# A state-space mixer on one core: twelve of its 64 weighings by C move from VectorE to GpSimd

## The chip, the core and the metric

The kernel runs on one core of a Trainium2 chip as a single launch. The core has five engines with queues of their own: TensorE (PE, matrix products into PSUM), VectorE (DVE), ScalarE (ACT), GpSimd (POOL) and SyncE (SP, which here issues DMAs). They meet only through semaphores. The metric is the device time of one execution in microseconds; before the change it is 974.49 us, the median of 3 runs from 973.16 to 974.83.

## The reference

Two layers act on x of 2 sequences, 1024 tokens each, 128 channels. The first is an attention with 16 heads and a mixture of 8 experts, the second a state-space mixer and a small coupled net; after each of the four parts comes a layer norm of x plus the part. The change touches the mixer alone:

```
xi, res = split(x @ W_in)                      # 256 channels each
u = silu(conv4(xi) + conv_b)
delta_r, Bm, Cm = split(u @ W_x)               # 8, 16 and 16 columns
delta = softplus(delta_r @ W_dt + b_dt)
A = -exp(A_log)                                # 256 channels x 16 states
h[t] = exp(delta[t] * A) * h[t-1] + delta[t] * Bm[t] * u[t]     # for each of the 16 states n
y[t] = sum over n of h[t, :, n] * Cm[t, n]
out = ((y + u * D) * silu(res)) @ W_out
```

## The kernel before

Channels lie on partitions and tokens on the free axis. The 256 channels make two tiles of 128, so the mixer has four groups q (2 sequences x 2 tiles) and 16 states in each: 64 scans, numbered k = 16q + n, each over 128 x 1024 in float32. One scan passes through all the engines:

- SP spreads row n of B from DRAM (`b_rows_d`) over 128 partitions into `Bs` (L480).
- POOL computes dBu = du x B (L701), where du is delta x u of the group.
- ACT computes dA = exp(delta x A) into one of two PSUM pairs (L903). It may do so when scan k-2 is over.
- DVE scans: h = dA x h + dBu into `hh` (L1277).
- PE spreads row n of C over the partitions with a selector matrix, 2 matmuls into the one pair `c_pair` (L1709).
- DVE weighs: hh = hh x C, in place (L1283).
- PE adds the weighed hh to y in the pair `y_pair` with an identity matrix (L1718). That is a float32 product, and the trace shows it as 4 matmuls of 512 columns for each k.

`hh`, `dBu` and `Bs` are rings of HRING = 4 slots. So scan k waits until the sum y has taken k-4 (semaphore `y_added`), POOL may compute dBu k when scan k-4 is over, and SP loads row k when dBu k-4 is done. The order on each engine is the order in which the code is written. DVE runs scan k+1, weigh k, scan k+2, weigh k+1 and so on; behind weigh 17, 33, 49 and at the very end stands `finish_y` (L1289, L1292), which reads the full sum of a group, multiplies it by the gate and lets PE start the next sum in the same pair (`y_read`). PE's list in the loop is: wait for weighing k, spread C for k+1, add k.

Delta is a softplus, computed as max(z, 0) + (ln(w) - c), with c = (w - 1) - exp(-|z|) as a correction for the rounding of w = 1 + exp(-|z|). ACT does abs, exp and ln, DVE the rest (L1244, L1247, L1250), and POOL the subtraction ln(w) - c, once for each group, all four of them ahead of the loop (L680). DVE then completes delta and du for group 0 (L1267, L1269) and the loop begins. Delta and du of the later groups are completed by POOL within the loop, behind dBu at n = 5 (L685) and n = 8 (L689).

Of the kernel before, what the change touches and what calls it, by code (L numbers as in the profile page):

```python
# [80 lines left out]
def build(nc, a, out):  # L81
    ctx = ExitStack()
    with ctx:
# [3 lines left out]
        def sem(name):  # L87
            return ctx.enter_context(nc.semaphore(name))

        def dram(name, shape, dt=F32):  # L90
            return nc.dram_tensor(name, shape, dt, kind="Internal").ap()
# [13 lines left out]

        picked_d = dram("picked_d", [2 * NTOK + SLOTS, C])

        b_rows_d = dram("b_rows_d", [B, ST_N, L])


        brow = sb("brow", [BROWS, P])
# [19 lines left out]
        def ar(nfloat):  # L131
            at = used[0]
            used[0] += nfloat
            assert used[0] <= ARENA, used[0]
            return AR[:, at:at + nfloat]
# [51 lines left out]
        rt = sb("rt", [P, 6, NT])  # L187
# [31 lines left out]
        b_rows = ar(NTOK)  # L219
# [43 lines left out]
        def s_(name):  # L263
            if name not in S:
                S[name] = sem(name)
            return S[name]
# [23 lines left out]
        def _(sp):  # L290
# [18 lines left out]
            m, f = "L1_attn_", "L1_ffn_"  # L309
# [160 lines left out]

            for b in range(B):
                sp.wait_ge(s_("bc_1"), 2 * b + 1)
                sp.dma_start(b_rows_d[b], b_rows[0:ST_N, b * L:(b + 1) * L]).then_inc(s_("b_rows_stored"), 16)

            sp.wait_ge(s_("b_rows_stored"), B * 16)
            for k in range(SCANS):
                if k >= HRING:
                    sp.wait_ge(s_("dBu_ready"), k - HRING + 1)
                b, n = k // (DT * ST_N), k % ST_N
                sp.dma_start(Bs[:, k % HRING, :], bass.AP(tensor=b_rows_d.tensor, offset=(b * ST_N + n) * L, ap=[[0, P], [1, L]]))\  # L480
                    .then_inc(s_(f"b_spread{k % HRING}"), 16)

            def twist(i, h):
                sp.wait_ge(s_("state_ready"), NCH * i + 2 * h + 2)
# [3 lines left out]

            for i in range(CYCLES):
                for h in range(B):  # L490
# [9 lines left out]
        def _(pool):  # L500
            g = nc.gpsimd
# [171 lines left out]
            g.tensor_copy(wx3[:, :, 96:104], wx[:, :, 0:RANK]).then_inc(s_("wx3_ready"), 1)  # L673
            ch.wait()
            pool.wait_ge(s_("wx3_ready"), 1)
            for q in range(B * DT):

                pool.wait_ge(s_("sp_ln"), q + 1)
                pool.wait_ge(s_("sp_c"), q + 1)
                g.tensor_tensor(sp_l[:, q, :], sp_l[:, q, :], du[:, q, :], ALU.subtract).then_inc(s_("sp_small"), 1)  # L680
            pool.wait_ge(s_("sp_small"), B * DT)
            pool.wait_ge(s_("bc_ready"), B)

            def finish_delta(q):
                g.tensor_tensor(delta[:, q, :], delta[:, q, :], sp_l[:, q, :], ALU.add).then_inc(s_("later_terms"), 1)  # L685

            def finish_du(q):
                pool.wait_ge(s_("later_terms"), 2 * q - 1)
                g.tensor_tensor(du[:, q, :], delta[:, q, :], uu[:, q, :], ALU.mult).then_inc(s_("later_terms"), 1)  # L689

            pool.wait_ge(s_("first_terms"), 2)
            pool.wait_ge(s_("sp_relu"), B * DT)
            pool.wait_ge(s_("u_ready"), B * DT)
            for k in range(SCANS):
                q, n = k // ST_N, k % ST_N
                if q > 0 and n == 0:
                    pool.wait_ge(s_("later_terms"), 2 * q)
                pool.wait_ge(s_(f"b_spread{k % HRING}"), 16 * (k // HRING + 1))
                if k >= HRING:
                    pool.wait_ge(s_("h_ready"), k - HRING + 1)  # L700
                g.tensor_tensor(dBu[:, k % HRING, :], du[:, q, :], Bs[:, k % HRING, :], ALU.mult)\  # L701
                    .then_inc(s_("dBu_ready"), 1)
                if q + 1 < B * DT and n == 5:
                    finish_delta(q + 1)
                if q + 1 < B * DT and n == 8:
                    finish_du(q + 1)


# [1 line left out]
        def _(act):  # L710
            sc = nc.scalar
# [11 lines left out]
            n = 0  # L723
# [8 lines left out]
            for c in range(NCH):  # L732
                act.wait_ge(s_("v_done"), c + 1)
                b, t0 = c // 2, 4 * (c % 2)
# [110 lines left out]
            def bc_part1(b):  # L845
                act.wait_ge(s_("bc_done"), b + 1)
                sl, src = slice(b * L, (b + 1) * L), pair[BC_PAIR[b]]
                sc.copy(low[96:96 + RANK, sl], src[96:96 + RANK, :]).then_inc(s_("low_ready"), 1)
                sc.copy(b_rows[0:ST_N, sl], src[0:ST_N, :]).then_inc(s_("bc_1"), 1)
                sc.copy(bc_parts[0:96, sl], src[0:96, :]).then_inc(s_("bc_1"), 1)  # L850

            def bc_part2(b):
# [36 lines left out]
            for q in range(B * DT):  # L889
                act.wait_ge(s_("sp_exp"), q + 1)  # L890
                act.wait_ge(s_("sp_w_ready"), q + 1)
                sc.activation(sp_l[:, q, :], sp_w[:, q, :], ACT.Ln).then_inc(s_("sp_ln"), 1)
            act.wait_ge(s_("rate_step"), 3)
            act.wait_ge(s_("sp_relu"), B * DT)
            for k in range(SCANS):
                q, n = k // ST_N, k % ST_N
# [53 lines left out]
            global_act(2, gf[:, :], bank[5][:, 0:B], ACT.Tanh, gb3[:, :], 0.5)  # L950
            for i in range(CYCLES):
                if i > 0:
# [4 lines left out]
                gelu2(i, 1)  # L957
                if i + 1 < CYCLES:
                    gelu1(i + 1, 0, 0)
                gelu3(i, 1)  # L960
                if i + 1 < CYCLES:
                    gelu1(i + 1, 0, 1)
# [8 lines left out]
        def _(dve):  # L971
# [28 lines left out]
            n = 0  # L1000
# [213 lines left out]

            v.tensor_scalar(alog[:, :, :], alog[:, :, :], LOG_RATE_MAX, None, ALU.min).then_inc(s_("rate_step"), 1)

# [55 lines left out]
            def scan(k):  # L1272
                dve.wait_ge(s_("dA_ready"), k + 1)
                dve.wait_ge(s_("dBu_ready"), k + 1)
                if k >= HRING:
                    dve.wait_ge(s_("y_added"), k - HRING + 1)
                v.tensor_tensor_scan(hh[:, k % HRING, :], dA_pair[k % 2][:, :], dBu[:, k % HRING, :], 0.0, ALU.mult, ALU.add)\  # L1277
                    .then_inc(s_("h_ready"), 1)

            def weigh(k):  # L1280
                dve.wait_ge(s_("h_ready"), k + 1)
                dve.wait_ge(s_("c_ready"), k + 1)
                v.tensor_tensor(hh[:, k % HRING, :], hh[:, k % HRING, :], c_pair[:, :], ALU.mult)\  # L1283
                    .then_inc(s_("hc_ready"), 1)

# [9 lines left out]
            for k in range(SCANS):  # L1295
                if k + 1 < SCANS:
                    scan(k + 1)
                weigh(k)
                if k >= ST_N and k % ST_N == 1:
                    finish_y(k // ST_N - 1)  # L1300
            finish_y(B * DT - 1)
# [68 lines left out]
        def _(pe):  # L1370
# [11 lines left out]
            for j in range(4):  # L1382
                last = t.matmul(bank[4 + j][:, 256:256 + C], basis[32 * j:32 * j + 32, :], wcosT[32 * j:32 * j + 32, :],
                                start=True, stop=True)
# [321 lines left out]
            def spread_c(k):  # L1706
                at = k // (DT * ST_N) * L
                for h in range(2):
                    ins = t.matmul(c_pair[:, h * CH:(h + 1) * CH], sel[:, ST_N + k % ST_N, :],  # L1709
                                   bc_parts[0:96, at + h * CH:at + (h + 1) * CH], start=True, stop=True)  # L1710
                ins.then_inc(s_("c_ready"), 1)

            def add_y(k):
                n = k % ST_N
                if n == 0 and k > 0:
                    pe.wait_ge(s_("y_read"), k // ST_N)
                for h in range(2):
                    ins = t.matmul(y_pair[:, h * CH:(h + 1) * CH], ident[:], hh[:, k % HRING, h * CH:(h + 1) * CH],  # L1718
                                   start=n == 0, stop=n == ST_N - 1)
                ins.then_inc(s_("y_added"), 1)  # L1720

            spread_c(0)
            for k in range(SCANS):
                pe.wait_ge(s_("hc_ready"), k + 1)
                if k + 1 < SCANS:
                    spread_c(k + 1)
                add_y(k)
            for c in range(NCH):
                pe.wait_ge(s_("y_ready"), DT * (c // 2) + DT)
                pe.wait_ge(s_("h_ready"), SCANS)  # L1730
                pe.wait_ge(s_("hc_ready"), SCANS)
                for k in range(4):
                    at = (c % 2) * CH + k * P
                    for d in range(DT):
                        last = t.matmul(bank[c][:, k * P:(k + 1) * P], gate[:, DT * (c // 2) + d, at:at + P], wout[:, d, :],
                                        start=d == 0, stop=d == DT - 1)
                last.then_inc(s_("mixer_out"), 1)
# [99 lines left out]
```

## Time and profile before

| | us |
|---|---|
| median of 3 runs | 974.49 |
| profiled execution, its own time | 975.71 |
| its span | 974.1 |
| mixer loop, first scan to the end of the last `finish_y` | 666.9 to 896.1 |
| busy over the whole span: PE, DVE | 747.0, 747.9 |
| busy over the whole span: ACT, POOL | 471.0, 398.5 |
| granted TensorE clock, mean over the span | 0.897 |

Engines are named as in the list above; PEld is the weight load of PE. In a timeline row the columns are the start in us from the start of the span, the time to the end of the last instruction of the row, engine, line, operation, tiles written and read, their shapes, and how many instructions the row holds; in brackets stands the idle time of the engine just before the row and what ended it. The granted clock (PEclk) is a share of 2.4 GHz: 1.00 is 2.4 GHz and 0.50 is 1.2 GHz. Ends of matmuls are modelled.

### The profile page before, as it was taken

To read this page: it belongs to the slowest core of one execution; us is meant where nothing else is said; L and a number is where in the kernel's file an instruction comes from. 1 tells how busy PE (TensorE), PEld (TensorE's weight loads), DVE (VectorE), ACT (ScalarE), POOL (GpSimd) and SP (SyncE) were. 2 spreads that over 40 slices of the span, in tenths; PEclk is the share of its full clock that TensorE was granted. 3 is DMA by queue.
4 is the path that set the end of the run, shared out by engine and by line. 5 is a ranking of instruction groups with operands and counts; after the bars stand their busy time and mean duration, and the time that the engine had idled before them with its cause. 6 is when DMAs were issued, how large, how long until landed. Compare 5 with 4: busy or idle time off the path is not lost.

```text
span 974.1 us, 12148 instructions
## 1 busy us (share of the span) xinstructions
PE 747.0 (77%) x3564; PEld 302.6 (31%) x3564; DVE 747.9 (77%) x1187; ACT 471.0 (48%) x549; POOL 398.5 (41%) x511
## 2 busy tenths in 40 slices
PE   5369999999999999969569971953657667668682
PEld 3212222222222222345447860411222222224211
DVE  3589999999999999555012116788999999998658
ACT  2237777777777777714113222783332323231452
POOL 3526633223322332006705452029977777570000
PEclk9669999999999999967879995955999989899796
DMA  4652122112111113120114313023543434420122
GB/s 124 211 196 55 53 55 54 50 54 54 54 51 52 56 51 87 37 63 28 52 50 139 103 58 92 3 90 129 191 155 130 166 121 166 150 88 0 44 70 60
DMA packets 57430, 83.77 MB, mean 86 GB/s; under 512 B 16211, under 2 KB 35078, under 8 KB 57382
## 3 DMA queue, kind: packets, MB, share of 16 engines
q1 hardware_dynamic: 44450, 66.19, 22.2%
q0 software_dynamic: 9472, 11.09, 3.9%
q10 hardware_dynamic: 3460, 5.89, 1.7%
q8 instruction: 26, 0.43, 0.2%
q14 instruction: 22, 0.18, 0.1%
HBM read 63.58 MB, written 16.16 MB: 82 GB/s over the span
## 4 chain that ended last, share of the span: by engine, by line
PE 39%; DVE 36%; issue 13%; DMA 4%; POOL 4%; ACT 3%; SPq 1%; DVEq 0%; ACTq 0%; POOLq 0%
DVE arena L1024 12%; PE pair L1431 10%; DVE arena L1283 7%; PE pair L1419 7%; PE pair L1510 7%; DVE arena L1277 5%; PE pair L1600 4%; PE pair L1611 4%; POOL slot_x_d L639 3%; DVE xnum L283 1%; DVE ln_stats L271 1%; PE pair L1660 1%; DVE arena L1342 1%; DVE xT L1343 1%; DMA arena<-xT 1%
## 5 line engine op out<-in xcount | busy, mean ns | idle before, releaser
L1024 DVE TENSOR_REDUCE arena<-pair 128x1 f32<-128x512 f32 x512 | 327.3, 686 | 20.6 <-PE pair L1421 16.2
L749 ACT ACTIVATE arena<-pair 128x1024 f32<-128x1024 f32 x256 | 248.1, 1021 | 94.5 <-PE pair L1431 94.5
L701 POOL TENSOR_TENSOR arena<-arena 128x1024 f32<-128x1024 f32 x64 | 150.2, 2355 | 50.7 <-DVE arena L1277 49.3
L1277 DVE TENSOR_TENSOR_SCAN arena<-pair,arena 128x1024 f32<-128x1024 f32 x64 | 145.9, 2281 | 2.7 <-POOL arena L701 2.7
L903 ACT ACTIVATE pair<-arena,alog 128x1024 f32<-128x1024 f32 x64 | 71.5, 1118 | 149.1 <-DVE arena L1277 149.1
L1510 PE MATMUL pair<-arena 128*32 128x512 f32 x1024 | 136.7, 606 | 0.6 <-ACT arena L749 0.6
L1718 PE MATMUL pair<-arena,ident 128*128 128x512 f32 x256 | 128.2, 625 | 11.7 <-DVE arena L1289 11.7
L1431 PE MATMUL pair<-arena 99*128 99x512 bf16 x512 | 134.8, 386 | 0.1
L1419 PE MATMUL pair<-arena 64*128 64x512 bf16 x256 | 102.8, 402 | 30.6 <-DVE arena L1024 22.7
L1421 PE MATMUL pair<-arena 64*128 64x512 bf16 x256 | 102.9, 402 | 0.0
L1709 PE MATMUL pair<-arena,sel 96*128 96x512 bf16 x128 | 40.7, 401 | 77.6 <-DVE arena L1283 72.2
L538 POOL TENSOR_TENSOR arena<-arena 128x8 bf16<-128x8 f32 x32 | 6.4, 199 | 201.2 <-DVE arena L1029 201.2
L1419 PEld LDWEIGHTS pair<-arena 64*128 64x128 bf16 x256 | 23.8, 93 | 181.7 <-DVE arena L1024 147.1
L1283 DVE TENSOR_TENSOR arena<-arena,pair 128x1024 f32<-128x1024 f32 x64 | 76.5, 1195 | 2.1 <-PE pair L1709 2.1
L1718 PEld LDWEIGHTS pair<-arena,ident 128*128 128x128 f32 x256 | 51.0, 201 | 56.7 <-issue 34.6
L803 ACT ACTIVATE arena<-pair,biasT 128x640 f32<-128x640 f32 x32 | 25.5, 796 | 80.9 <-PE pair L1600 80.9
L642 POOL DMA_INDIRECT picked_d<-arena,back_i x40 | 38.8, 970 | 58.1 <-DVE arena L1180 42.2
L1431 PEld LDWEIGHTS pair<-arena 99*128 99x128 bf16 x512 | 39.8, 98 | 62.3 <-ACT arena L749 18.4
L1709 PEld LDWEIGHTS pair<-arena,sel 96*128 96x128 bf16 x128 | 8.3, 100 | 131.7 <-DVE arena L1283 120.1
L1156 DVE COPY arena<-pair 128x640 f32<-128x640 f32 x8 | 6.6, 826 | 51.2 <-PE pair L1589 51.2
L533 POOL DMA_DIRECT2D arena<-q_parts_d x64 | 35.9, 561 | 23.4 <-DMA k_parts_d<-arena 12.5
L533 POOL DMA_DIRECT2D arena<-k_parts_d x64 | 38.9, 608 | 7.3 <-issue 6.1
(259 smaller groups left out, 938.9 us busy)
## 6 DMA issues: line engine op xcount, KB each, us to landing
arena<-b_rows_d SPq DMA_DIRECT2D x64, 512.0 KB, 3.7
arena<-in_L_ffn_w SPq DMA_DIRECT2D x16, 256.0 KB, 2.9
arena<-q_parts_d SPq DMA_DIRECT2D x32, 96.0 KB
arena<-q_parts_d POOLq DMA_DIRECT2D x32, 96.0 KB, 2.4
arena<-k_parts_d SPq DMA_DIRECT2D x32, 96.0 KB
arena<-xT SPq DMA_DIRECT2D x12, 256.0 KB
slot_x_d<-zero ACTq DMA_DIRECT2D x4, 645.0 KB, 8.5
arena<-slot_x_d SPq DMA_DIRECT2D x8, 322.5 KB, 4.1
```

Source lines behind the costliest of these rows:

```text
L533: pool.dma_start(dst, bass.AP(tensor=parts.tensor, offset=u * HD * 3 * L + at, ap=ap))\
L701: g.tensor_tensor(dBu[:, k % HRING, :], du[:, q, :], Bs[:, k % HRING, :], ALU.mult)\
L749: sc.activation(probs[:, kt % NPROB, :], st_pair[kt % 2][:, :], ACT.Exp, scale=SCALE)\
L903: sc.activation(dA_pair[k % 2][:, :], delta[:, q, :], ACT.Exp, scale=alog[:, q % DT, n:n + 1])\
L1024: v.reduce_max(mx[:, mslot, n // 2, n % 2:n % 2 + 1], ring_bank[item % 3], AX).then_inc(s_("ring_read"), 1)
L1277: v.tensor_tensor_scan(hh[:, k % HRING, :], dA_pair[k % 2][:, :], dBu[:, k % HRING, :], 0.0, ALU.mult, ALU.add)\
L1283: v.tensor_tensor(hh[:, k % HRING, :], hh[:, k % HRING, :], c_pair[:, :], ALU.mult)\
L1419: t.matmul(ring_bank[item % 3], qbuf[0:TOP, slot, qt * P:(qt + 1) * P], kbuf[0:TOP, slot, 0:CH], start=True, stop=True).then_inc(s_("ring_ ...
L1421: t.matmul(ring_bank[(item + 1) % 3], q2[TOP:P, slot, qt * P:(qt + 1) * P], k2[TOP:P, slot, :], start=True, stop=True).then_inc(s_("ring_f ...
L1431: return t.matmul(st_pair[kt % 2][:, h * CH:(h + 1) * CH], kbuf[0:99, slot, kt * P:(kt + 1) * P], qbuf[0:99, slot, h * CH:(h + 1) * CH], s ...
L1510: ins = t.matmul(pv_bank[32 * g:32 * g + 32, :], vst[:, s % 2, kt, :], probs[:, kt % NPROB, h * CH:(h + 1) * CH], start=kt < 2, stop=kt >= ...
L1718: ins = t.matmul(y_pair[:, h * CH:(h + 1) * CH], ident[:], hh[:, k % HRING, h * CH:(h + 1) * CH], start=n == 0, stop=n == ST_N - 1)
```

## The change

Twelve k are in `POOL_WEIGHED`: 6, 10, 14, 22, 26, 30, 38, 42, 46, 50, 54 and 58.

- For these, POOL multiplies hh by the row of C, behind dBu k+2. The row is spread by a DMA from DRAM into one buffer `Cs`, on SP's queue behind row k+2 of B. It waits until the weighing before on POOL is over. `b_rows_d` now holds the 16 rows of C too, and ACT copies 32 rows to it instead of 16.
- DVE leaves these weighings out, and PE leaves the spreading of C out for them.
- PE adds k+1 before k for each of the twelve, and the waits of DVE's scans on `y_added` follow this order.
- Of POOL's four subtractions for the softplus, three move into the loop, behind dBu at n = 3; the second step of du moves from n = 8 to n = 10.
- ACT runs one small exp ahead of the loop, so that the table of exp is loaded there.

```diff
+POOL_WEIGHED = [k for k in range(B * DT * ST_N) if k % 4 == 2 and (k % ST_N > 2 or k > SCANS - ST_N) and k < SCANS - 2]
...
+def y_order():
+    order = list(range(SCANS))
+    for k in POOL_WEIGHED:
+        order[k], order[k + 1] = k + 1, k
+    return order
...
         sp_l = ar(4 * L).rearrange("p (s n) -> p s n", s=4)
+        Cs = sp_l[:, 0, :]
...
+                if k - 2 in POOL_WEIGHED:
+                    m = POOL_WEIGHED.index(k - 2)
+                    sp.wait_ge(s_("first_terms"), 1)
+                    if m > 0:
+                        sp.wait_ge(s_("hp_ready"), m)
+                    sp.dma_start(Cs[:, :], bass.AP(tensor=b_rows_d.tensor, offset=row_at(k - 2, ST_N), ap=[[0, P], [1, L]]))\
+                        .then_inc(s_("c_spread"), 16)
...
-            for q in range(B * DT):
+            def small_term(q):
 
                 pool.wait_ge(s_("sp_ln"), q + 1)
                 pool.wait_ge(s_("sp_c"), q + 1)
                 g.tensor_tensor(sp_l[:, q, :], sp_l[:, q, :], du[:, q, :], ALU.subtract).then_inc(s_("sp_small"), 1)
-            pool.wait_ge(s_("sp_small"), B * DT)
+
+            small_term(0)
...
+            def weigh(k):
+                m = POOL_WEIGHED.index(k)
+                pool.wait_ge(s_("c_spread"), 16 * (m + 1))
+                pool.wait_ge(s_("h_ready"), k + 1)
+                g.tensor_tensor(hh[:, k % HRING, :], hh[:, k % HRING, :], Cs[:, :], ALU.mult).then_inc(s_("hp_ready"), 1)
...
+                if k - 2 in POOL_WEIGHED:
+                    weigh(k - 2)
+                if q + 1 < B * DT and n == 3:
+                    small_term(q + 1)
...
-                if q + 1 < B * DT and n == 8:
+                if q + 1 < B * DT and n == 10:
                     finish_du(q + 1)
...
-                sc.copy(b_rows[0:ST_N, sl], src[0:ST_N, :]).then_inc(s_("bc_1"), 1)
+                sc.copy(b_rows[0:2 * ST_N, sl], src[0:2 * ST_N, :]).then_inc(s_("bc_1"), 1)
...
+            sc.activation(rt[:, 5, :], rt[:, 0, :], ACT.Exp)
...
                 if k >= HRING:
-                    dve.wait_ge(s_("y_added"), k - HRING + 1)
+                    dve.wait_ge(s_("y_added"), Y_ORDER.index(k - HRING) + 1)
...
-                weigh(k)
+                if k not in POOL_WEIGHED:
+                    weigh(k)
...
-            for k in range(SCANS):
-                pe.wait_ge(s_("hc_ready"), k + 1)
-                if k + 1 < SCANS:
-                    spread_c(k + 1)
+            for k in Y_ORDER:
+                if k in POOL_WEIGHED:
+                    pe.wait_ge(s_("hp_ready"), POOL_WEIGHED.index(k) + 1)
+                else:
+                    j = DVE_WEIGHED.index(k) + 1
+                    pe.wait_ge(s_("hc_ready"), j)
+                    if j < len(DVE_WEIGHED):
+                        spread_c(DVE_WEIGHED[j])
                 add_y(k)
```

VectorE, from scan 7 on, before. SCALAR_TENSOR_TENSOR (L1277) is the scan and TENSOR_TENSOR (L1283) the weighing; pair0 and pair2 hold dA of even and odd k, pair1 is `c_pair`:

```order
L1277 SCALAR_TENSOR_TENSOR arena<-pair2,arena 128x1024 [waits y_added,dBu_ready,dA_ready]
L1283 TENSOR_TENSOR arena<-arena,pair1 128x1024 [waits c_ready,h_ready]
L1277 SCALAR_TENSOR_TENSOR arena<-pair0,arena 128x1024 [waits y_added,dBu_ready,dA_ready]
L1283 TENSOR_TENSOR arena<-arena,pair1 128x1024 [waits c_ready,h_ready]
L1277 SCALAR_TENSOR_TENSOR arena<-pair2,arena 128x1024 [waits y_added,dBu_ready,dA_ready]
```

The same place now, where the scan is L1312 and the weighing L1318:

```order
L1312 SCALAR_TENSOR_TENSOR arena<-pair2,arena 128x1024 [waits y_added,dBu_ready,dA_ready]
L1312 SCALAR_TENSOR_TENSOR arena<-pair0,arena 128x1024 [waits y_added,dBu_ready,dA_ready]
L1318 TENSOR_TENSOR arena<-arena,pair1 128x1024 [waits c_ready,h_ready]
L1312 SCALAR_TENSOR_TENSOR arena<-pair2,arena 128x1024 [waits y_added,dBu_ready,dA_ready]
L1318 TENSOR_TENSOR arena<-arena,pair1 128x1024 [waits c_ready,h_ready]
L1312 SCALAR_TENSOR_TENSOR arena<-pair0,arena 128x1024 [waits y_added,dBu_ready,dA_ready]
```

Weigh 6 is gone from between scans 7 and 8. Then follow weigh 7, scan 9, weigh 8 and scan 10.

TensorE at the same place before, for k = 6 and 7. L1709 spreads C for the next k and L1718 adds to y:

```order
L1709 MATMUL pair<-arena,sel 128x512 [waits hc_ready]
L1709 MATMUL pair<-arena,sel 128x512
L1718 MATMUL pair<-arena,ident 128x512 x2
L1709 MATMUL pair<-arena,sel 128x512 [waits hc_ready]
L1709 MATMUL pair<-arena,sel 128x512
L1718 MATMUL pair<-arena,ident 128x512 x2
```

And now, for k = 7, 6 and 8 (L1745 spreads, L1754 adds; `hp_ready` is POOL's weighing, `hc_ready` that of DVE):

```order
L1745 MATMUL pair<-arena,sel 128x512 [waits hc_ready]
L1745 MATMUL pair<-arena,sel 128x512
L1754 MATMUL pair<-arena,ident 128x512 x2
L1754 MATMUL pair<-arena,ident 128x512 [waits hp_ready]
L1754 MATMUL pair<-arena,ident 128x512
L1745 MATMUL pair<-arena,sel 128x512 [waits hc_ready]
L1745 MATMUL pair<-arena,sel 128x512
L1754 MATMUL pair<-arena,ident 128x512 x2
```

The add of 6 stands behind the add of 7, so behind a wait for DVE's weighing of 7. Two adds follow each other there with no wait on DVE between them.

## Rows read from the trace of the kernel before

**Rows 1.** Waits in 666 to 890 us: who waited for whom, total us, times, longest.

```profile
POOL arena L701 <- DVE arena L1277: 49.3, 43, 3.4
```

**Rows 2.** Timeline of one scan period of the loop, DVE and PE.

```profile
681.38 1.20 DVE L1283 TENSOR_TENSOR arena<-arena,pair 128x1024 f32<-128x1024 f32 x1
...
682.50 2.28 DVE L1277 TENSOR_TENSOR_SCAN arena<-pair,arena 128x1024 f32<-128x1024 f32 x1
...
682.64 0.60 PE L1709 MATMUL pair<-arena,sel 96*128 96x512 bf16 x2 [0.51 <-DVE arena L1283]
...
683.08 1.88 PE L1718 MATMUL pair<-arena,ident 128*128 128x512 f32 x4
...
684.70 1.20 DVE L1283 TENSOR_TENSOR arena<-arena,pair 128x1024 f32<-128x1024 f32 x1
...
685.81 2.28 DVE L1277 TENSOR_TENSOR_SCAN arena<-pair,arena 128x1024 f32<-128x1024 f32 x1
```

**Rows 3.** Timeline of the second scan, which follows the first directly.

```profile
669.18 2.29 DVE L1277 TENSOR_TENSOR_SCAN arena<-pair,arena 128x1024 f32<-128x1024 f32 x1
```

**Rows 4.** Timeline of the loop's end, with two adds behind each other.

```profile
888.25 1.20 DVE L1283 TENSOR_TENSOR arena<-arena,pair 128x1024 f32<-128x1024 f32 x1
...
889.51 0.60 PE L1709 MATMUL pair<-arena,sel 96*128 96x512 bf16 x2 [0.99 <-DVE arena L1283]
...
889.95 3.60 PE L1718 MATMUL pair<-arena,ident 128*128 128x512 f32 x8
...
893.59 1.28 DVE L1289 SCALAR_TENSOR_TENSOR arena<-arena,biasT,pair 128x1024 f32<-128x1024 f32 x1 [2.14 <-PE pair L1718]
```

**Rows 5.** Timeline of PE around the second `finish_y`.

```profile
782.47 0.60 PE L1709 MATMUL pair<-arena,sel 96*128 96x512 bf16 x2 [0.99 <-DVE arena L1283]
786.97 3.78 PE L1718 MATMUL pair<-arena,ident 128*128 128x512 f32 x4 [3.90 <-DVE arena L1289]
790.54 0.87 PE L1709 MATMUL pair<-arena,sel 96*128 96x512 bf16 x2
```

**Rows 6.** Windows: us, busy (count) of PE, PEld, DVE, ACT, POOL; PEclk, DMA share, GB/s.

```profile
684.00:728.00 44.00, 29.46 (x77) 10.70 (x75) 44.00 (x28) 14.65 (x14) 37.24 (x17) 1.00 0.51 179
...
729.00:730.00 1.00, 0.00 (x0) 0.00 (x0) 1.00 (x1) 0.00 (x0) 1.00 (x2) 0.82 0.71 184
...
733.00:734.00 1.00, 1.00 (x5) 0.50 (x4) 1.00 (x1) 0.00 (x0) 0.00 (x0) 0.97 0.87 356
...
784.00:785.00 1.00, 0.00 (x0) 0.00 (x0) 1.00 (x2) 0.35 (x1) 1.00 (x1) 0.63 0.23 37
...
791.00:792.00 1.00, 1.00 (x4) 0.60 (x3) 1.00 (x2) 0.28 (x1) 0.17 (x1) 0.96 0.17 66
```

**Rows 7.** An earlier idle stretch of PE: its timeline.

```profile
29.12 3.08 PE L1401 MATMUL pair<-weff,xT 128*128 128x128 f32 x16 [2.69 <-DVE arena L1007]
```

**Rows 8.** Windows right behind it.

```profile
30.00:32.00 2.00, 2.00 (x11) 1.90 (x9) 1.24 (x3) 1.05 (x3) 1.01 (x2) 0.50 0.00 0
```

**Rows 9.** Timeline from the softplus of the last group to the first scan.

```profile
651.47 11.67 POOL L680 TENSOR_TENSOR arena<-arena 128x1024 f32<-128x1024 f32 x4 [51.26 <-ACT arena L892]
...
654.41 3.25 DVE L1250 SCALAR_TENSOR_TENSOR arena<-arena 128x1024 f32<-128x1024 f32 x1
...
660.97 3.25 DVE L1269 TENSOR_TENSOR arena<-arena 128x1024 f32<-128x1024 f32 x1
...
664.44 4.64 POOL L701 TENSOR_TENSOR arena<-arena 128x1024 f32<-128x1024 f32 x2 [1.30 <-issue]
...
666.91 2.29 DVE L1277 TENSOR_TENSOR_SCAN arena<-pair,arena 128x1024 f32<-128x1024 f32 x1 [2.69 <-POOL arena L701]
```

**Rows 10.** Timeline: L1250 and L1292 while POOL does no arithmetic.

```profile
638.44 1.23 DVE L1250 SCALAR_TENSOR_TENSOR arena<-arena 128x1024 f32<-128x1024 f32 x1
...
843.72 1.25 DVE L1292 TENSOR_TENSOR arena<-arena 128x1024 f32<-128x1024 f32 x1
```

**Rows 11.** DMA issues of the page: KB each, median us to landing.

```profile
arena<-b_rows_d SPq DMA_DIRECT2D x64, 512.0 KB, 3.7
```

More of the change, by code:

```diff
@@ L46 @@
 LOG_RATE_MAX = 80.0
+POOL_WEIGHED = [k for k in range(B * DT * ST_N) if k % 4 == 2 and (k % ST_N > 2 or k > SCANS - ST_N) and k < SCANS - 2]
+DVE_WEIGHED = [k for k in range(B * DT * ST_N) if k not in POOL_WEIGHED]
+def y_order():
[3 more added lines that the diff above has]
+    return order
+Y_ORDER = y_order()
 CYCLES = 3
@@ L106, in build @@
         picked_d = dram("picked_d", [2 * NTOK + SLOTS, C])
-        b_rows_d = dram("b_rows_d", [B, ST_N, L])
+        b_rows_d = dram("b_rows_d", [B, 2 * ST_N, L])
         brow = sb("brow", [BROWS, P])
@@ L472, in _, with row_at @@
                 sp.wait_ge(s_("bc_1"), 2 * b + 1)
-                sp.dma_start(b_rows_d[b], b_rows[0:ST_N, b * L:(b + 1) * L]).then_inc(s_("b_rows_stored"), 16)
+                sp.dma_start(b_rows_d[b], b_rows[0:2 * ST_N, b * L:(b + 1) * L]).then_inc(s_("b_rows_stored"), 16)
+            def row_at(k, first_row):
+                return (k // (DT * ST_N) * 2 * ST_N + first_row + k % ST_N) * L
             sp.wait_ge(s_("b_rows_stored"), B * 16)
@@ L478, in _ @@
                     sp.wait_ge(s_("dBu_ready"), k - HRING + 1)
-                b, n = k // (DT * ST_N), k % ST_N
-                sp.dma_start(Bs[:, k % HRING, :], bass.AP(tensor=b_rows_d.tensor, offset=(b * ST_N + n) * L, ap=[[0, P], [1, L]]))\
+                sp.dma_start(Bs[:, k % HRING, :], bass.AP(tensor=b_rows_d.tensor, offset=row_at(k, 0), ap=[[0, P], [1, L]]))\
                     .then_inc(s_(f"b_spread{k % HRING}"), 16)
+                if k - 2 in POOL_WEIGHED:
[5 more added lines that the diff above has]
+                        .then_inc(s_("c_spread"), 16)
             def twist(i, h):
@@ L680, in _ @@
                 g.tensor_tensor(sp_l[:, q, :], sp_l[:, q, :], du[:, q, :], ALU.subtract).then_inc(s_("sp_small"), 1)
-            pool.wait_ge(s_("sp_small"), B * DT)
+            small_term(0)
             pool.wait_ge(s_("bc_ready"), B)
             def finish_delta(q):
+                pool.wait_ge(s_("sp_small"), q + 1)
                 g.tensor_tensor(delta[:, q, :], delta[:, q, :], sp_l[:, q, :], ALU.add).then_inc(s_("later_terms"), 1)
@@ L1281, in weigh @@
                 dve.wait_ge(s_("h_ready"), k + 1)
-                dve.wait_ge(s_("c_ready"), k + 1)
+                dve.wait_ge(s_("c_ready"), DVE_WEIGHED.index(k) + 1)
                 v.tensor_tensor(hh[:, k % HRING, :], hh[:, k % HRING, :], c_pair[:, :], ALU.mult)\
@@ L1713, in add_y @@
             def add_y(k):
-                n = k % ST_N
-                if n == 0 and k > 0:
+                place = Y_ORDER.index(k) % ST_N
+                if place == 0 and k > 0:
                     pe.wait_ge(s_("y_read"), k // ST_N)
@@ L1718, in add_y @@
                     ins = t.matmul(y_pair[:, h * CH:(h + 1) * CH], ident[:], hh[:, k % HRING, h * CH:(h + 1) * CH],
-                                   start=n == 0, stop=n == ST_N - 1)
+                                   start=place == 0, stop=place == ST_N - 1)
                 ins.then_inc(s_("y_added"), 1)
             spread_c(0)
-            for k in range(SCANS):
-                pe.wait_ge(s_("hc_ready"), k + 1)
-                if k + 1 < SCANS:
-                    spread_c(k + 1)
+            for k in Y_ORDER:
[6 more added lines that the diff above has]
+                        spread_c(DVE_WEIGHED[j])
                 add_y(k)
@@ L1730, in _ @@
                 pe.wait_ge(s_("h_ready"), SCANS)
-                pe.wait_ge(s_("hc_ready"), SCANS)
+                pe.wait_ge(s_("hc_ready"), len(DVE_WEIGHED))
                 for k in range(4):
```

## The prediction

> **What bounds the kernel now.** I read the waits of the loop first, then a scan period in the timeline, then the places where PE stood idle, and last the stretch ahead of the loop. From 684 to 728 us DVE is busy for all 44.00 us, PE for 29.46 at the full clock of 2.4 GHz, and POOL for 37.24 [rows 6]. POOL's waits are for the scans, 49.3 us in 43 of its 64 products [rows 1]. So DVE sets the pace: a period is 685.81 - 682.50 = 3.31 us, of which scan to weighing is 2.20 and weighing to scan 1.11 [rows 2]. Within it PE works from 682.64 to 683.08 + 1.88 = 684.96, 2.32 us, and is idle for the other 0.99. With these short gaps its clock stays at 2.4 GHz for the whole 44 us.
>
> **Part 1: a weighing leaves DVE.** Two scans directly behind each other start 669.18 - 666.91 = 2.27 us apart [rows 3, 9]. The second may have been held for a few hundredths by POOL's product, so 2.20 (scan to weighing) is the other bound. A missing weighing saves 3.31 - 2.27 = 1.04 to 1.11 us of DVE, and twelve save 12.5 to 13.3 us. That is the gain if nothing else is late.
>
> **Part 2: what is late next.** The add of k stands behind the add of k+1 on PE, and this one waits for DVE's weighing of k+1. Let T be the end of that weighing. DVE goes on with scan k+3, weigh k+2, and would start scan k+4 at T + 3.23 (in rows 2 a weighing ends at 682.58 and the next scan but one starts at 685.81). Scan k+4 writes the slot of k, so it needs the add of k. PE has to spread C for k+2, add k+1 and add k. The loop's end shows just this load [rows 4]: the weighing ends at 889.45, the spread starts at 889.51, eight matmuls run from 889.95 to 893.55, DVE's waiting instruction starts at 893.59. That is T + 4.14. DVE stalls for 4.14 - 3.23 = 0.91 us, with PE at its full clock. Twelve times, 10.9 us. Behind the stalled scan k+4 stands all of DVE, and ACT and POOL wait for its scans. What is left of part 1 is 12.5 to 13.3 less 10.9 = 1.6 to 2.4 us; I take 2.0.
>
> **Part 3: PE's clock.** The order also bunches PE's work. With scan k+4 at T + 4.14, weigh k+3 ends at T + 4.14 + 2.20 + 1.20 = T + 7.54. PE spreads and adds k+3 until T + 9.92 (2.32 us of work and 0.06 to start). Then comes the place of the missing weighing: scan k+5, scan k+6 and weigh k+5 run, which ends at T + 13.05 to 13.12 (4 x 3.31 = 13.24 less what a period gains). PE is idle for 3.2 us in every such period, instead of 0.99 at a time.
>
> What the clock does then can be read where PE now waits for `finish_y`. PE's last matmul before the second one ends at 782.47 + 0.60 = 783.07 [rows 5]. The mean clock of 784 to 785 is 0.63, which is 0.26 us at 1.00 and the rest at 0.50, so it fell to 1.2 GHz at 784.26: 1.2 us behind the last matmul. It rose at 791.08 (0.96 in 791 to 792). At the first `finish_y` it fell at 729.64 (0.82) and rose at 733.06 (0.97) [rows 6]. So a low stretch is 3.4 or 6.8 us long here. An earlier idle stretch of only 2.69 us has 0.50 behind it as well [rows 7, 8]. While low, PE's add takes 3.78 instead of 1.88 us and the spread 0.87 instead of 0.60 [rows 2, 5]. So an idle of 3.2 us makes the clock fall, by every comparable row, and the low stretch lies over the next T, where PE holds up scan k+4.
>
> The price: x us at half clock while PE works towards the add of k cost x/2. If the clock falls 1.2 us into the idle time, at T - 2.0, and is low for 3.4 us, x is 1.4 and the cost 0.7 us. If it falls just before T and stays low for 6.8, x is 6.8 and the cost 3.4. I take the middle, 2.1 us, in all twelve periods: 25 us.
>
> The Trainium skill ("TensorE: Matmul & The Clock Gate") has two sections on this. "HAM oscillation — how this bites in real kernels" blames one long idle gap for a fall; read strictly, with the gaps of this loop below the length that it names, it would spare the twelve and give the first rival's time. "A second HAM failure mode: psum-queue depth-cycling" says that frequent small idle times between groups of matmuls are enough; it gives the forecast. The fall 1.2 us behind the last matmul sides with the second.
>
> **Part 4: POOL.** Its products start 664.44 to 666.74 apart, 2.3 us (4.64 for two). It gets twelve products and three subtractions more, 15 x 2.3 = 35 us, against 49.3 us of waits [rows 1]. So it stays below the bound, at (64 + 6 + 15) x 2.3 = 196 us of a loop of 229 (666.9 to 896.1). Behind its weighing of k stands dBu k+3. It is ready at the end of scan k + 2 x 2.36 + 0.15, while scan k+3 comes about 4.7 + 2.2 = 7 us behind that end. In group 0, where three extra products come close together, a wait of up to 1 us can arise: 0 to 1, taken within the rounding. SP's wait for the weighing before is over four scans ahead of the use of the row, and a row lands in 3.7 us [rows 11]. Twelve loads of 512 KB more raise the DMA share from 0.51 to about 0.6 [rows 6]. I cost them at nothing; if a row came late, the wait would be at most its 3.7 us of landing, twelve times 44 us, with no row that speaks for it.
>
> **Part 5: the stretch ahead of the loop.** POOL's four subtractions begin at 651.47 and last 11.67 us. Beside them L1250 takes 3.25 us instead of 1.23, and L1269 3.25, where an all-SBUF product takes 1.25 with POOL quiet [rows 9, 10]. With one subtraction left, POOL is quiet from 653.8. L1250 starts at 654.41 as before, then L1267 at about 655.6 and L1269 at 656.9, ending at 658.1. POOL follows in 0.2 us, the first scan 2.47 us later (664.44 to 666.91 today): 660.8 instead of 666.91. That saves 6.1 us; 5 if one of the three is still held for a time. Scan 0 waits for POOL [rows 9], not for ACT, and ACT has from L1267's end to the scan, 656.9 to 660.8, for its first dA; so I take the small exp on ACT, which moves the table load ahead, at nothing.
>
> **The sum.** Loop: -2.0 + 25 = +23. Ahead of it: -6.1. Together +17 us on the profiled execution's own time of 975.7, or 992.7; the median of the runs is 1.2 lower, so 991.5. The rest of the kernel is not touched; the clock may be caught at another point in it, which I put at 1 us either way.
>
> **The rivals.**
> First, the clock holds at 2.4 GHz through gaps of 3.2 us, which are shorter than the 3.90 at the `finish_y`. Then it is -2.0 - 6.1: 966.4, faster. For it speaks only that length; against it the fall 1.2 us into the gap, and the 2.69 us. 0.08.
> Second, the clock falls, but only in some of the periods, or always low for its shorter time: from 3 falls at 2.1 to 12 at 0.9, so +6 to +11 on 966.4, which is 972 to 978. 0.10.
> Third, PE at 1.2 GHz becomes the bound of nearly the whole loop. A period of four k with three spreads and four adds then takes 3 x 0.88 + 4 x 3.42 = 16.3 us against 13.1, so +3.2 more, twelve times 39 instead of 25: 1005. It is against this that the clock rises again 3.4 or 6.8 us later once PE is busy. 0.05.
> Fourth, POOL becomes the bound because its products last longer than alone, up to the 3.3 us that it and DVE take beside each other ahead of the loop (11.67 / 4 = 2.9 at least). 85 x 2.9 = 247 us against 229, so about +12 with the gain of 6: 987. In the loop the products keep 2.3 us because scan and weighing take one operand from PSUM. 0.03.
> My forecast, falls in nearly all the periods: 0.74, with 982 to 1000 of its own.
>
> **How the numbers follow.** The time is 991.5. The range of 976 to 1000 leaves out the first rival, half of the second and the third: 0.18. Runs of this kernel differ by 0.17%, so 0.2% (2 us) is what can be told from no change. Faster, below 972.5: the first rival and a little of the second, 0.10. Within 0.2%, up to 976.4: 0.04. Slower 0.86.
>
> **What would show it.** In the profile of the changed kernel: DVE's scans of k+4 (L1312) wait for PE's adds (L1754), about 12 times, 1 us at the full clock and 2 to 4 at the low one; PEclk in the slices of the loop drops from 0.9 and more to 0.6 to 0.8; the first scan stands at about 660.8; POOL's waits are shorter but not gone, and it holds up DVE for less than 2 us. If the clock stays at 1.00 in the loop, parts 1 and 2 stand alone and the time is below before. If DVE waits for POOL or POOL for `c_spread`, part 4 is wrong.

## The result: 984.85 us, 1.06% slower

The changed kernel takes 984.85 us (median of 4 runs, 983.36 to 987.1), the kernel before beside it 974.02 (4 runs, 973.16 to 974.83). The ratio is 1.0106, with an interval of 1.0092 to 1.012. The profiled execution took 984.84 us, its span 983.2 us against 974.1. The forecast was 991.5.

In the loop DVE and POOL, who waited for whom (total us, times, longest), in the profile of the changed kernel:

```profile
DVE arena L1312 <- PE pair L1754: 29.3, 12, 4.0
POOL arena L719 <- DVE arena L1312: 28.9, 10, 4.4
...
POOL arena L731 <- DVE arena L1312: 3.4, 2, 2.4
DVE arena L1312 <- POOL arena L731: 2.6, 1, 2.6
```

The first row did not exist before. Twelve scans (L1312) wait for PE's adds (L1754), one for each weighing that left DVE, 29.3 us in all. DVE still waits for POOL once only, at the loop's start. POOL's waits are 28.9 + 3.4 = 32.3 us, down from 49.3 [rows 1]; it does not bound the loop.

The stretch ahead of the loop, in the timeline (start, us, engine, line; columns as before):

```profile
651.46 2.35 POOL L702 TENSOR_TENSOR arena<-arena 128x1024 f32<-128x1024 f32 x1 [50.58 <-ACT arena L926]
...
654.40 1.22 DVE L1285 SCALAR_TENSOR_TENSOR arena<-arena 128x1024 f32<-128x1024 f32 x1
...
655.54 1.22 DVE L1302 TENSOR_TENSOR arena<-arena 128x1024 f32<-128x1024 f32 x1
656.79 1.23 DVE L1304 TENSOR_TENSOR arena<-arena 128x1024 f32<-128x1024 f32 x1
...
660.62 4.56 DVE L1312 TENSOR_TENSOR_SCAN arena<-pair,arena 128x1024 f32<-128x1024 f32 x2 [2.60 <-POOL arena L731]
```

With POOL quiet from 653.8 on, the three DVE products take 1.2 us each instead of 3.3, and the first scan stands at 660.62 instead of 666.91 [rows 9]: 6.3 us, where 6.1 were forecast.

From the first scan to the start of the last `finish_y` the loop takes 902.73 - 660.62 = 242.1 us, against 893.59 - 666.91 = 226.7 [rows 4, 9]. The balance closes to 0.3 us: 226.7 - 12 x 1.13 + 29.3 = 242.4. (Two scans behind each other start 2.18 us apart, 4.46 us for both, so a missing weighing saves 3.31 - 2.18 = 1.13.)

Now one of the twelve waits in which the clock had fallen. First the timeline of DVE and PE:

```profile
758.79 4.46 DVE L1312 TENSOR_TENSOR_SCAN arena<-pair,arena 128x1024 f32<-128x1024 f32 x2
...
759.37 1.88 PE L1754 MATMUL pair<-arena,ident 128*128 128x512 f32 x4
...
763.17 1.20 DVE L1318 TENSOR_TENSOR arena<-arena,pair 128x1024 f32<-128x1024 f32 x1
...
764.42 1.03 PE L1745 MATMUL pair<-arena,sel 96*128 96x512 bf16 x2 [3.17 <-DVE arena L1318]
765.24 6.08 PE L1754 MATMUL pair<-arena,ident 128*128 128x512 f32 x8
...
771.46 2.29 DVE L1312 TENSOR_TENSOR_SCAN arena<-pair,arena 128x1024 f32<-128x1024 f32 x1 [3.79 <-PE pair L1754]
```

Then the granted clock (the number behind the busy times of the five engines, ahead of DMA share and GB/s) in the same place, and in the last part of the loop, the whole loop last:

```profile
763.00:764.00 1.00, 0.00 (x0) 0.00 (x0) 1.00 (x2) 0.72 (x1) 1.00 (x1) 0.70 0.46 176
764.00:765.00 1.00, 0.58 (x2) 0.31 (x3) 1.00 (x2) 0.40 (x1) 1.00 (x2) 0.50 0.87 320
...
770.00:771.00 1.00, 1.00 (x3) 0.29 (x2) 0.00 (x0) 0.00 (x0) 0.00 (x0) 0.88 0.52 201
...
862.00:896.00 34.00, 23.34 (x62) 9.57 (x61) 31.24 (x19) 11.35 (x10) 23.90 (x11) 1.00 0.29 103
...
660.00:900.00 240.00, 162.00 (x353) 64.26 (x354) 207.88 (x122) 70.61 (x63) 197.87 (x85) 0.86 0.45 158
```

PE is idle from 761.25 for 3.17 us, because the two scans run there with no weighing between them. Its clock falls from 2.4 to 1.2 GHz at 763.4 (0.70 as the mean of that microsecond), 2.2 us into the idle time. It is back at 2.4 GHz at 770.2 (0.88), so it was low for 6.8 us. The eight matmuls of the two adds take 6.08 us instead of 3.60 [rows 4], and scan 30 waits 3.79 us.

In the next period the low stretch is shorter. The timeline of PE, then the clock:

```profile
780.41 1.01 PE L1745 MATMUL pair<-arena,sel 96*128 96x512 bf16 x2 [3.17 <-DVE arena L1318]
...
780.00:781.00 1.00, 0.59 (x2) 0.32 (x3) 1.00 (x2) 0.40 (x1) 1.00 (x2) 0.74 1.05 352
...
783.00:784.00 1.00, 1.00 (x3) 0.48 (x2) 0.67 (x1) 0.71 (x1) 1.00 (x2) 0.56 0.35 119
```

Here the clock falls at 780.48, just as PE has begun again, and rises at 783.88. Scan 34 waits 2.61 us.

And one of the waits with the clock at 2.4 GHz:

```profile
887.56 2.28 DVE L1312 TENSOR_TENSOR_SCAN arena<-pair,arena 128x1024 f32<-128x1024 f32 x1
887.70 0.61 PE L1745 MATMUL pair<-arena,sel 96*128 96x512 bf16 x2 [3.17 <-DVE arena L1318]
888.15 3.60 PE L1754 MATMUL pair<-arena,ident 128*128 128x512 f32 x8
...
891.88 2.29 DVE L1312 TENSOR_TENSOR_SCAN arena<-pair,arena 128x1024 f32<-128x1024 f32 x1 [0.92 <-PE pair L1754]
```

The idle time is the same 3.17 us, but the clock is 1.00 throughout, and the wait is 0.92 us. Of the twelve waits four are 0.92 (scans 14, 54, 58 and 62) and eight are 2.55 to 3.96 us. The eight are of two kinds: four of 2.55 to 2.62 us beside low stretches of 3.4 us (scans 10, 26, 34 and 46), and four of 3.73 to 3.96 beside low stretches of 6.8 us (scans 18, 30, 42 and 50). At the full clock alone all twelve would be 12 x 0.92 = 11.0 us. The clock adds 29.3 - 11.0 = 18.3 us: 1.7 us in four places and 2.9 in four, 2.3 on average.

### The profile page after: what moved, and what is told of

The parts are those of the page before. It is cut to its first block, busy times and chain, and to the rows that moved or that the text cites. A ratio compares the mean times of both kernels' runs of the same rounds, so it can differ in the third digit from the quotient of the medians.

```text
span 983.2 us, 12123 instructions
## 1 busy us (share of the span) xinstructions
PE 752.6 (77%) x3540; PEld 307.0 (31%) x3540; DVE 726.5 (74%) x1175; ACT 470.9 (48%) x550; POOL 424.5 (43%) x523
## 4 chain that ended last, share of the span: by engine, by line
PE 46%; DVE 30%; issue 9%; POOL 6%; DMA 4%; ACT 3%; SPq 1%; DVEq 0%; ACTq 0%; POOLq 0%
DVE arena L1059 12%; PE pair L1467 10%; PE pair L1754 7%; PE pair L1455 7%; PE pair L1546 7%; PE pair L1636 4%; DVE arena L1312 4%; PE pair L1647 4%; DVE arena L1318 4%; POOL slot_x_d L661 3%; POOL arena L731 2%; PE pair L1745 1%; DVE xnum L296 1%; DVE ln_stats L284 1%; PE pair L1696 1%
## 5 line engine op out<-in xcount | busy, mean ns | idle before, releaser
L1312 DVE TENSOR_TENSOR_SCAN arena<-pair,arena 128x1024 f32<-128x1024 f32 x64 | 144.9, 2279 | 31.9 <-PE pair L1754 29.3
L731 POOL TENSOR_TENSOR arena<-arena 128x1024 f32<-128x1024 f32 x64 | 151.6, 2393 | 8.0 <-DVE arena L1304 4.3
L1754 PE MATMUL pair<-arena,ident 128*128 128x512 f32 x256 | 140.4, 686 | 13.0 <-DVE arena L1324 13.0
L1745 PE MATMUL pair<-arena,sel 96*128 96x512 bf16 x104 | 36.7, 440 | 79.9 <-DVE arena L1318 71.8
L1754 PEld LDWEIGHTS pair<-arena,ident 128*128 128x128 f32 x256 | 57.4, 225 | 72.6 <-issue 51.3
L1318 DVE TENSOR_TENSOR arena<-arena,pair 128x1024 f32<-128x1024 f32 x52 | 62.1, 1195 | 2.1 <-PE pair L1745 2.1
L1745 PEld LDWEIGHTS pair<-arena,sel 96*128 96x128 bf16 x104 | 7.9, 103 | 120.8 <-DVE arena L1318 101.6
```

## The experiments

Two theories stood at the start. A: PE's shifted order makes scan k+4 late by 0.92 us, and bunches PE's work so that its clock falls in the idle stretch, which makes most waits longer. B: POOL's weighing comes late and holds PE up. The runs are in two sets and a last one, each with its own runs of the kernel before; a ratio is to those. Their medians are 975.3 to 975.5 us, against the 974.02 beside the changed kernel, so a difference between the changed kernel and a run below is uncertain by some 1.5 us.

### The softplus part alone

On the kernel before, only this part of the change, with the small exp on ACT:

```diff
-            for q in range(B * DT):
+            def small_term(q):
...
+            small_term(0)
...
+                if q + 1 < B * DT and n == 3:
+                    small_term(q + 1)
...
-                if q + 1 < B * DT and n == 8:
+                if q + 1 < B * DT and n == 10:
```

> The kernel before with only the softplus part of the change: three subtractions in the loop, the second step of du at n = 10, the small exp. Both theories expect the first scan some 6.2 us earlier (it came at 660.6 instead of 666.9 in the changed kernel) and an unchanged loop of 229 us: 967.5 to 968.5. If the three extra products hold the scans up, which neither theory expects, the time is above 969.

Measured: 968.49 us (967.91 to 970.09), ratio 0.9928 (0.991 to 0.9946). The first scan stands at 660.73, and from there to the last `finish_y` it is 227.3 us against 226.7. So this part is worth 6 to 7 us by itself, as both theories had it. The rest of the change costs 984.85 - 968.49 = 16.4 us by the medians, 242.1 - 227.3 = 14.8 us of it in the loop.

### PE's order alone

```diff
-                dve.wait_ge(s_("y_added"), k - HRING + 1)
+                dve.wait_ge(s_("y_added"), Y_ORDER.index(k - HRING) + 1)
...
                     spread_c(k + 1)
-                add_y(k)
+                if k not in LATE:
+                    add_y(k)
+                if k - 1 in LATE:
+                    add_y(k - 1)
```

`LATE` holds the twelve k; nothing moves to POOL and no row of C comes by DMA.

> The kernel before with only PE's order shifted: DVE weighs all 64, POOL and DMA do nothing new, but PE adds k+1 before k for the same twelve k. Theory A (PE's order makes scan k+4 late by 0.92 us and the idle stretch of PE lets its clock fall, which lengthens most of the twelve waits): DVE waits for the adds twelve times, 0.9 us at the full clock and up to 4 at the low one, 25 to 35 us in all, time 999 to 1009. Theory B (the waits come from POOL, whose weighing reaches PE late): without POOL's weighings there is nothing to wait for, 974 to 976.

Measured: 1009.84 us (1008.69 to 1010.77), ratio 1.0353 (1.0334 to 1.0372). Its waits in the loop:

```profile
DVE arena L1288 <- PE pair L1729: 36.8, 12, 4.0
...
DVE arena L1288 <- POOL arena L712: 2.7, 1, 2.7
```

Twelve waits for PE's adds again, without any weighing on POOL. Eleven of them are 2.3 to 4.0 us, one 0.92. Theory B is out as the cause of the waits: the order by itself makes them. It came out 1 us above the range of A, with 36.8 us of waits where 25 to 35 were expected.

DVE weighs all 64 here, so PE's idle stretch ahead of the eleven longer waits is shorter, 2.71 us. Yet the clock falls in it, or within 1 us behind it, all eleven times. The first, PE and the clock:

```profile
694.33 1.03 PE L1720 MATMUL pair<-arena,sel 96*128 96x512 bf16 x2 [2.71 <-DVE arena L1294]
...
693.00:694.00 1.00, 0.00 (x0) 0.00 (x0) 1.00 (x2) 0.81 (x1) 1.00 (x1) 0.84 0.42 94
```

### PE kept busy in the idle stretch

The changed kernel, but the spread of C for k+1 of the twelve is done six times.

```diff
-                for h in range(2):
+                for h in [0, 1] * (6 if k - 1 in POOL_WEIGHED else 1):
                     ins = t.matmul(c_pair[:, h * CH:(h + 1) * CH], sel[:, ST_N + k % ST_N, :],
```

> The changed kernel, but the spread of C for k+1 of the twelve k, which PE does in the idle stretch ahead of each shifted pair, is done 6 times over (5 x 0.44 = 2.2 us more work for PE in a stretch of 3.2 us idle; the product is the same). Theory A: the clock stays at 2.4 GHz outside the three waits for finish_y, all twelve waits shrink to 0.92 us, so 29.3 us of waits become about 11 and the time is 984.9 - 18.3 = 966.6, from 964.5 to 969. Theory B, or a bound by PE's own work: more work for PE cannot help, 984 or more.

Measured: 972.38 us (970.68 to 975.08), ratio 0.9975 (0.9963 to 0.9986). DVE's waits in the loop, by what ended them:

```profile
DVE arena L1312 <- PE pair L1754: 9.7, 11, 0.9
```

The same place in its timeline:

```profile
755.49 2.76 PE L1745 MATMUL pair<-arena,sel 96*128 96x512 bf16 x12 [1.44 <-DVE arena L1318]
...
758.09 1.88 PE L1754 MATMUL pair<-arena,ident 128*128 128x512 f32 x4
...
760.98 0.60 PE L1745 MATMUL pair<-arena,sel 96*128 96x512 bf16 x2 [1.01 <-DVE arena L1318]
761.42 3.60 PE L1754 MATMUL pair<-arena,ident 128*128 128x512 f32 x8
...
765.15 2.29 DVE L1312 TENSOR_TENSOR_SCAN arena<-pair,arena 128x1024 f32<-128x1024 f32 x1 [0.92 <-PE pair L1754]
```

PE has 120 matmuls more to do (12 x 5 x 2), and the kernel takes 12.5 us less than the changed one. No wait for PE's adds is over 0.92 us. That shows the clock's part: 29.3 us of waits became 9.7. The time is still 3 us above the range of A, and 5.8 above its 966.6. Most of that is one row, `finish_y`'s product with the gate:

```profile
721.62 7.37 DVE L1327 TENSOR_TENSOR arena<-arena 128x1024 f32<-128x1024 f32 x1
```

It takes 7.37 us where it takes 1.2 to 2.6 in the kernel before and in the changed one. The three such products within the loop take 7.37, 1.96 and 1.25 us here against 1.22, 2.57 and 1.24 in the changed kernel, 5.5 us more.

### The adds in order

The changed kernel with `y_order` returning 0, 1, 2, ...:

```diff
-    for k in POOL_WEIGHED:
-        order[k], order[k + 1] = k + 1, k
```

> The changed kernel with PE's adds in the order of k (the identity for the order), everything else as it is: POOL weighs the twelve, their C rows come by DMA. Theory A: both the 0.92 us and the falls of the clock are gone; DVE saves 12 x 1.13 = 13.5 us in the loop, less 1 to 2 us where POOL's extra products come close together, time 984.9 - 29.3 + 1.5 = 957, from 955 to 960. Theory B (POOL late): PE now waits for POOL in the middle of its list, its spread of C for the next weighing comes late and the waits move to DVE's weighings; 975 or more.

Measured: 972.64 us (971.01 to 974.38), ratio 0.997 (0.9956 to 0.9983). It missed A's range by 13 us and lies just below B's. Yet no scan waits for PE's adds in it. What B describes happens, PE waits for POOL's weighings four times, 4.7 us in all, but DVE's weighings do not come late by it: they wait for PE once, 0.8 us, at the loop's end. DVE and POOL in its timeline at the first `finish_y` (DVE, then POOL):

```profile
719.90 1.28 DVE L1322 SCALAR_TENSOR_TENSOR arena<-arena,biasT,pair 128x1024 f32<-128x1024 f32 x1
721.21 8.60 DVE L1325 TENSOR_TENSOR arena<-arena 128x1024 f32<-128x1024 f32 x1
729.74 2.28 DVE L1310 TENSOR_TENSOR_SCAN arena<-pair,arena 128x1024 f32<-128x1024 f32 x1
...
719.49 4.64 POOL L729 TENSOR_TENSOR arena<-arena 128x1024 f32<-128x1024 f32 x2
724.10 2.33 POOL L707 TENSOR_TENSOR arena<-arena 128x1024 f32<-128x1024 f32 x1
726.40 2.33 POOL L729 TENSOR_TENSOR arena<-arena 128x1024 f32<-128x1024 f32 x1
732.16 2.35 POOL L729 TENSOR_TENSOR arena<-arena 128x1024 f32<-128x1024 f32 x1 [3.43 <-DVE arena L1310]
```

The product with the gate starts at 721.21 and ends at 729.8. POOL works without a gap from before that until 726.40 + 2.33 = 728.73; the product ends 1.1 us behind, about its own length. Here it gets in between no two of POOL's products and comes through only behind the last. The three within the loop take 8.60, 8.62 and 6.31 us, against 2.54, 2.54 and 1.25 before: 23.5 - 6.3 = 17.2 us. This is a new theory, C: POOL's products hold the all-SBUF product up. Its rival D holds that DVE would have waited there anyway.

The Trainium skill ("SBUF — State Buffer", section "Who interferes with whom") says that DVE with two SBUF inputs and a POOL instruction lock each other out for a whole instruction. The row agrees, and goes further: the product is held for the rest of one of POOL's instructions and for three whole ones, not for one.

It is not always held so long. The changed kernel at its second `finish_y`, POOL and DVE:

```profile
790.05 2.34 POOL L709 TENSOR_TENSOR arena<-arena 128x1024 f32<-128x1024 f32 x1
...
790.91 2.57 DVE L1327 TENSOR_TENSOR arena<-arena 128x1024 f32<-128x1024 f32 x1
...
792.36 5.82 POOL L731 TENSOR_TENSOR arena<-arena 128x1024 f32<-128x1024 f32 x2
```

POOL has no idle time between L709 and L731, and still the product ends at 793.5, 1.1 us behind L709; this time POOL is held, its two products take 5.82 us instead of 4.65, the first of them 3.32. The other two such products of the changed kernel take 1.2 us, and one of POOL's beside each takes 3.32 as well. Ahead of the loop of the kernel before, too, DVE's three products took 3.3 us each while POOL's four ran without a gap [rows 9]. So POOL's work can hold the product for several instructions, or only to the end of the one that runs; what decides between the two, no run here shows. It also means that DVE and POOL do not meet only through semaphores, as the section on the core has it.

### The product with the gate reads PSUM

The adds in order, and `finish_y` keeps its sum in PSUM, so the product has one operand in SBUF.

```diff
-                v.scalar_tensor_tensor(uu[:, q, :], uu[:, q, :], biasT[:, D_ROW + d:D_ROW + d + 1], y_pair[:, :],
+                v.scalar_tensor_tensor(y_pair[:, :], uu[:, q, :], biasT[:, D_ROW + d:D_ROW + d + 1], y_pair[:, :],
                                        ALU.mult, ALU.add).then_inc(s_("y_read"), 1)
...
-                v.tensor_tensor(gate[:, q, :], gate[:, q, :], uu[:, q, :], ALU.mult).then_inc(s_("y_ready"), 1)
+                v.tensor_tensor(gate[:, q, :], gate[:, q, :], y_pair[:, :], ALU.mult).then_inc(s_("y_ready"), 1)
...
-                    pe.wait_ge(s_("y_read"), k // ST_N)
+                    pe.wait_ge(s_("y_ready"), k // ST_N)
```

> The changed kernel with the adds in order and finish_y rewritten: u x D + y goes back into the PSUM pair and the product with the gate reads it there, so it has one operand in SBUF instead of two; PE's next sum waits for that product. Theory C (with POOL nearly always at work, the all-SBUF product of VectorE waits behind POOL's products, 8.6, 8.6 and 6.3 us instead of 1.2, and nothing else is lost): three products of 1.2 us, 972.6 - 19.8 = 952.8, plus up to 1.2 us at each of three places for PE's later start, so 953 to 957. Rival D (the long product only shows where DVE would have waited in any case, for POOL's products behind it): the time moves to DVE's waits for POOL, 968 or more.

Measured: 958.97 us (958.82 to 960.07), ratio 0.9834 (0.9804 to 0.9864). DVE in its timeline:

```profile
720.04 1.22 DVE L1325 TENSOR_TENSOR arena<-arena,pair 128x1024 f32<-128x1024 f32 x1
721.18 2.28 DVE L1310 TENSOR_TENSOR_SCAN arena<-pair,arena 128x1024 f32<-128x1024 f32 x1
726.06 1.22 DVE L1316 TENSOR_TENSOR arena<-arena,pair 128x1024 f32<-128x1024 f32 x1 [2.60 <-PE pair L1743]
```

1.22 us instead of 8.60, with POOL at work all around. C holds and D is out. The range was missed by 2 us, since PE begins its next sum later, and at half clock: 2.60, 2.60 and 1.77 us of new waits at the three places, 7.0 in all.

### POOL steps aside

The adds in order and `finish_y` as it was; POOL waits behind dBu 19, 35 and 51 until the product is over.

```diff
+                if q > 0 and n == 3:
+                    pool.wait_ge(s_("y_ready"), q)
```

> The changed kernel with the adds in order, and POOL waits behind dBu 19, 35 and 51 until finish_y's product is over. Theory C: the product has at most the rest of POOL's product before it in its way, so 1.2 to 3.5 us instead of 8.6, 8.6 and 6.3; POOL is thrown back by some 3 us each time and may hold up a scan by 1 to 3 us behind it: 957 to 964. Rival D: no gain, 970 or more, since POOL has even less time.

Measured: 962.71 us (961.32 to 964.78), ratio 0.9864 (0.9833 to 0.9895). The three products take 1.22 to 1.23 us here, and the time lies in C's range. A wait added to POOL makes the kernel 10 us faster than the adds in order alone. It says the same as the run before by another edit.

### Fifteen weighings on POOL

The gate from PSUM, the adds in order, and three k more:

```diff
-POOL_WEIGHED = [k for k in range(B * DT * ST_N) if k % 4 == 2 and (k % ST_N > 2 or k > SCANS - ST_N) and k < SCANS - 2]
+POOL_WEIGHED = [k for k in range(B * DT * ST_N) if k % 4 == 2 and k < SCANS - 2]
```

> As the kernel with the gate from PSUM, with fifteen weighings on POOL instead of twelve (every k with k % 4 = 2 below 62). POOL then has 64 + 6 + 3 + 15 = 88 products of 2.31 us, 203 us, DVE 64 x 3.31 - 15 x 1.13 + 10 = 205 us: if the two overlap as well as that, 3 us faster than with twelve; if POOL holds the scans up in group after group, the same time or up to 3 us slower.

Measured: 958.1 us (957.22 to 960.44), ratio 0.9828 (0.9795 to 0.986): not told apart from the 958.97 with twelve. Three weighings fewer on DVE are worth 3.4 us; the loop got 1.5 us shorter (216.8 against 218.3), and 3.1 us of new waits stand in its first group, where POOL's products now follow each other without a pause.

### C ahead at the group changes

As the kernel with the gate from PSUM, and PE spreads C for k = 18, 34 and 50 before it waits for the pair of the sum.

```diff
+                if k > 0 and k % ST_N == 0:
+                    continue
+                if k > ST_N and k % ST_N == 1:
+                    add_y(k - 1)
                 add_y(k)
```

> The kernel with the gate from PSUM and the adds in order, and at the three group changes PE spreads C for k = 18, 34 and 50 before it waits for the sum's pair, then adds 16 and 17 (and so on) together. With the gate from PSUM, VectorE waited there 2.6, 2.6 and 1.8 us for PE, whose clock had fallen to 1.2 GHz in the wait. Expected: the weighing no longer waits; scan 20 waits about 0.4 us for the add of 16 at half clock (3.4 us from the end of the product, where the scan would start 3.3 us behind it). 7.0 us of waits become 1 to 2, time 959.0 - 5 = 954, from 953 to 956. Rival: the wait only moves from the weighing to the scans behind it, 958 to 959.

Measured: 957.52 us (955.8 to 958.29), ratio 0.9809 (0.9793 to 0.9826). The loop from first scan to last `finish_y` is 876.16 - 660.85 = 215.3 us against 876.71 - 658.46 = 218.3 with the gate from PSUM alone, so 3 us of the expected 5 came and the median lies 1.5 us above the range given. At the third change of group the wait of 1.77 us stayed. By the medians it is the fastest of all, 1.9% below the kernel before; its runs overlap with those of the kernel with fifteen.

## Why the prediction was right, and where its size was off

**Ahead of the loop**: -6.1 forecast, 6.3 in the trace. Right, and shown alone by the first run.

**A weighing leaves DVE**: 12.5 to 13.3 us forecast; 12 x 1.13 = 13.6 measured. The pitch of two scans is 2.18 us, just under the lower bound taken.

**The late add**: 0.91 us each forecast, 0.92 in the four waits at the full clock. Right, and it is PE's order that makes it: it stays when POOL weighs nothing.

**The clock**: this is the term of wrong size. 25 us were put down, as 2.1 us in all twelve periods; it measured 18.3 us, 2.3 us in eight periods and nothing in four. So the mean price of one fall was about right, and their number was not. The step that failed reads "an idle of 3.2 us makes the clock fall, by every comparable row". The idle time was as forecast, 3.17 us, but at 884.5 to 887.7 the clock stayed at 2.4 GHz through it, and the three other waits of 0.92 us are those of the full clock too. The rule of the price, half of the time that PE works at half clock, holds: 3.4 / 2 = 1.7 for scan 34, and (770.2 - 764.4) / 2 = 2.9 for scan 30. Its inputs did not. The fall was put 1.2 us into the idle time; it came 2.0 to 3.3 us behind PE's last matmul, so a short low stretch cost 1.7 us and not 0.7, and a long one 2.9 and not 3.4. That the middle of 2.1 came near the mean of 2.3 is in part luck. The sign named beforehand, slices of the loop at 0.6 to 0.8, came in part: the page of the profile has 0.7 in four of the loop's ten slices and 0.8 or more in the others, and the loop's mean is 0.86.

**POOL**: nothing forecast, and its waits show nothing for it in this kernel. What the prediction did not see is that POOL's products can hold DVE's all-SBUF product in the loop for several of their own lengths. In the changed kernel this did not happen; with PE's adds in order it costs 17 us. The fourth rival named contention, but put it in the loop's POOL products. They kept 2.3 to 2.45 us in every run, but for three in the changed kernel and two in the one with PE kept busy, which took 3.3 us beside `finish_y`'s product.

**The sum**: -13.6 + 11.0 + 18.3 - 6.3 = +9.4 against +9.1 between the spans and +10.8 between the medians. The forecast of +17 was too high by 6 to 8 us, 6.7 of it from the clock. Of the rivals, the one in which the clock holds is refuted (0.70 and 0.50 in the rows), that in which PE bounds nearly the whole loop too (0.86 over the loop). The measured time lies between the second rival's 972 to 978 and the forecast: falls in some periods, at the full price.

## What to carry to other kernels

When work is moved off the engine that bounds a loop, write down for the place it left who gets its input later and who stands idle: here adding k+1 ahead of k made the add of k late, and with the clock that cost 29.3 us, more than the freed 13.6. Count idle time of PE by where it falls and not by its sum, for the same work bunched costs a clock. And before GpSimd is filled up with moved work, look for VectorE's products with both operands in SBUF, which GpSimd's products can hold up; giving such an instruction an operand in PSUM took 8.6 us down to 1.2.

## What the runs showed of the hardware

- The clock can fall or stay after idle times of equal length: 3.17 us before 764.42 with a fall 2.2 us into it, 3.17 us before 887.70 without one. With PE's order alone changed, stretches of only 2.71 us came with a fall in eleven cases of eleven. The idle length does not decide it alone; what else does is left open here.
- A low stretch in these places lasts 3.4 or 6.8 us, and costs half of the time that PE works in it: 1.7 and 2.9 us.
- More work on PE can make a kernel faster: 120 redundant matmuls took 12.5 us off.
- VectorE's product of two SBUF operands was held by GpSimd's products in one kernel for 8.60 us against 1.22, until 1.1 us behind the last of them, and in another got in between two of them, while the GpSimd product behind it took 3.32 us instead of 2.35. Scans and weighings, with one operand in PSUM, kept 2.28 and 1.20 us beside GpSimd's products.
